# A selective scan with two layer norms and a feed-forward product on eight cores: the work ahead of the first scan, dealt out again between GpSimd and VectorE

### Which function is being tuned?

```python
def attn(x, x_proj_w, dt_proj_w, dt_proj_b, A_log, D_param):      # x: 8 x 2048 x 2048
    x_dbl = einsum('bld,kd->blk', x, x_proj_w)                    # 128 + 16 + 16 columns
    delta_un, Bm, Cm = x_dbl[..., :128], x_dbl[..., 128:144], x_dbl[..., 144:]
    delta = softplus(einsum('blr,dr->bld', delta_un, dt_proj_w) + dt_proj_b)
    A = -exp(A_log)
    delta_a_exp = exp(einsum('bld,dn->bldn', delta, A))
    delta_b_x = einsum('bld,bln,bld->bldn', delta, Bm, x)
    # along l: state = delta_a_exp * state + delta_b_x;  y = sum_n state * C
    return y + x * D_param
def ffn(x, weight, scale):
    out = einsum('bln,nk->blk', x, weight) * scale
    ...                                                           # norm, tanh, clipping by row
x = layernorm(x + attn(x, ...))
x = layernorm(x + ffn(x, ...))
```

### What does the change do?

- `u` of tiles 0 and 1 moves from VectorE to GpSimd: tile 0 ahead of GpSimd's diagonals, tile 1 after its first three. VectorE goes to its two diagonals at once.
- The projection weights are loaded in quarters, each issued ahead of its quarter of x; TensorE waits for each. The last quarter of x comes in two halves.
- SyncE transposes tile 1's u after the loads of `C_rep`.
- Of C's three diagonals only the first is made ahead of GpSimd's products; the others follow at steps 2 and 4.
- The separate semaphore `u_h` is gone; `xpw_in` becomes four, and `xh` is new.

```diff
--- before.py
+++ after.py
@@ -28,7 +28,7 @@
 RD = 1.0 / DM
 
 SEMS = (
-    "const_in", "xpw_in", "dtw_in", "wc0", "wc1", "xq0", "xq1", "xq2",
+    "const_in", "xpw0", "xpw1", "xpw2", "xpw3", "xh", "dtw_in", "wc0", "wc1", "xq0", "xq1", "xq2",
     "xq3", "bct_in",
     "bc_scr", "ut0", "ut1", "ut2", "rt_in", "et0", "et1", "w0", "w1",
     "out_st", "memsets",
...
@@ -171,11 +171,6 @@
 def mean_last(dt):
 
     return max(107 + dt, NP * dt + 17)
-
-
-def tile_u(j):
-
-    return ("u_h", j + 1) if j < 2 else ("u", j - 1)
 
 
 def gth(k):
@@ -347,9 +342,9 @@
             e.dma_start(out=out[:], in_=in_).then_inc(S["const_in"], 16)
         s.sync_bc(e, 0)
         s.sync_ut(e, 0)
-        s.sync_ut(e, 1)
         for p in GP:
             s.sync_crep(e, 0, p)
+        s.sync_ut(e, 1)
         for k in range(NK):
             c, st = divmod(k, STEPS)
             j, p = divmod(k, NP)
@@ -470,7 +465,7 @@
 
     def sync_ut(s, e, j):
         S = s.sem
-        e.wait_ge(S[tile_u(j)[0]], tile_u(j)[1])
+        e.wait_ge(S["u"], j + 1)
         if j >= 3:
             e.wait_ge(S["b_mm"], (j - 2) * NP)
         e.dma_start_transpose(out=s.uT[:, j % 3, :, :],
@@ -517,21 +512,28 @@
 
     def gpsimd_program(s, e):
         S = s.sem
-        e.dma_start(out=s.c_xpw[:], in_=s.xpw_d).then_inc(S["xpw_in"], 16)
         for q in range(4):
+            e.dma_start(out=s.c_xpw[:, q * 4:q * 4 + 4, :],
+                        in_=s.xpw_d[:, q * 4:q * 4 + 4, :]
+                        ).then_inc(S["xpw%d" % q], 16)
             s.gpsimd_x(e, 0, q)
         e.dma_start(out=s.c_dtw[:], in_=s.dtw_d).then_inc(S["dtw_in"], 16)
-        for p in range(NH, NP):
+        s.tile_u(e, 0)
+        for p in range(NH, 5):
             s.diag_b(e, 0, p, S["diag"])
-        for w in range(NTP):
-            s.diag_c(e, 0, w)
+        s.tile_u(e, 1)
+        for p in range(5, NP):
+            s.diag_b(e, 0, p, S["diag"])
+        s.diag_c(e, 0, 0)
         for k in range(NK):
             c, st = divmod(k, STEPS)
             j, p = divmod(k, NP)
             if k > 0 and (k - 1) % NP in GP:
                 s.gpsimd_cmul(e, k - 1)
+            if k in (2, 4):
+                s.diag_c(e, 0, k // 2)
             if p == 4 and j + 2 < NJ:
-                s.tile_u(e, j + 2, S["u"])
+                s.tile_u(e, j + 2)
             if p == 6 and NDT <= j + 2 < NJ:
                 s.gpsimd_carry(e, j + 2)
             for g in range(NKT):
@@ -575,14 +577,17 @@
         S = s.sem
         if c * 4 + q >= 6:
             e.wait_ge(S["d_mm"], (c * 4 + q - 6) * 4 + 4)
-        j = c * NDT + q * 4
+        j = (c * NDT + q * 4) % 24
         xin = s.xT_d.rearrange("(dt p) l -> p dt l", p=128)[
             :, q * 4:q * 4 + 4, c * TL:(c + 1) * TL]
-        e.dma_start(out=s.x_b[:, j % 24:j % 24 + 4, :], in_=xin
+        n = 2 if c == 0 and q == 3 else 4
+        e.dma_start(out=s.x_b[:, j:j + n, :], in_=xin[:, 0:n, :]
                     ).then_inc(S["xq%d" % q], 16)
-
-    def tile_u(s, e, j, done):
-
+        if n < 4:
+            e.dma_start(out=s.x_b[:, j + n:j + 4, :], in_=xin[:, n:4, :]
+                        ).then_inc(S["xh"], 16)
+
+    def tile_u(s, e, j):
         S = s.sem
         c, dt = divmod(j, NDT)
         e.wait_ge(S["sp_ln"], j + 1)
@@ -591,7 +596,7 @@
         if j >= 2:
             e.wait_ge(S["ut%d" % ((j - 2) % 3)], ((j - 2) // 3 + 1) * 16)
         e.tensor_tensor(s.u_b[:, j % 2, :], s.delta[:, j % 3, :],
-                        s.x_slot(j), ALU.mult).then_inc(done, 1)
+                        s.x_slot(j), ALU.mult).then_inc(S["u"], 1)
 
     def gpsimd_carry(s, e, j):
 
@@ -745,10 +750,12 @@
 
     def tensor_program(s, e):
         S = s.sem
-        e.wait_ge(S["xpw_in"], 16)
         for dt in range(NDT):
             if dt % 4 == 0:
+                e.wait_ge(S["xpw%d" % (dt // 4)], 16)
                 e.wait_ge(S["xq%d" % (dt // 4)], 16)
+            if dt == 14:
+                e.wait_ge(S["xh"], 16)
             s.bc_mm(e, 0, dt)
             s.du_mm(e, 0, dt, s.ps_f(0))
         e.wait_ge(S["dtw_in"], 16)
@@ -1137,7 +1144,7 @@
         S = s.sem
         e.wait_ge(S["dpre_mm"], j + 1)
         if j >= 3:
-            e.wait_ge(S[tile_u(j - 3)[0]], tile_u(j - 3)[1])
+            e.wait_ge(S["u"], j - 2)
             e.wait_ge(S["dae"], (j - 2) * NP)
         dt = j % NDT
         e.activation(s.delta[:, j % 3, :], src, AF.Exp, bias=s.c_dtb[:, dt:dt + 1]
@@ -1378,8 +1385,6 @@
             e.tensor_scalar(s.c_diag[:, dt, :], s.eye_b[:],
                             s.c_D1[:, dt:dt + 1], None, ALU.mult
                             ).then_inc(S["diag_d"], 1)
-        for j in range(2):
-            s.tile_u(e, j, S["u_h"])
         for p in range(NH):
             s.diag_b(e, 0, p, S["diag_h"])
         for k in range(NK):
```

More of the change, by code:

```diff
@@ L42 @@
     "a_neg", "diag_d", "diag_h", "diag", "diag_c", "scan", "row", "row_t", "r2",
-    "cmul", "u_h", "u",
+    "cmul", "u",
     "part_mm", "part_ev", "wr0", "wr1", "st_mm",
```

### Where does the old version spend its time?

The page is one execution under the profiler, slowest core; times in us unless marked ns, Lnnn a source line. Parts: engine busy times, 40 slices in busy tenths (PEclk is TensorE's granted clock), DMA queues, the critical chain, the costliest instruction groups (busy, mean ns, idle before and its releaser), DMA issues.

```text
span 1285.3 us, 27617 instructions; the slowest of 8 cores (1274.0 to 1285.3 us)
## 1 busy us (share of the span) xinstructions
PE 940.7 (73%) x8529; PEld 578.0 (45%) x8529; DVE 1190.1 (93%) x615; ACT 989.8 (77%) x1711; POOL 958.3 (75%) x656
## 2 busy tenths in 40 slices
PE   3456666766688996766688997667589998878852
PEld 1344444444445554444454554444355554445421
DVE  1999999999999999999999899999999999999725
ACT  1576766777677899899777698899877798999544
POOL 1976776667986676788996567788997666799932
PEclk9588888888899999888799899888889999998976
DMA  7487788665669974243659875435549965465855
GB/s 109 91 130 142 132 112 152 104 119 97 128 91 201 170 144 83 50 117 79 164 84 169 181 145 91 54 89 120 128 92 165 171 141 104 95 152 147 161 108 157
DMA packets 336430, 159.62 MB, mean 124 GB/s; under 512 B 311216, under 2 KB 319632, under 8 KB 334496
## 3 DMA queue, kind: packets, MB, share of 16 engines
q1 hardware_dynamic: 325680, 133.32, 53.1%
q0 software_dynamic: 10608, 24.55, 11.5%
HBM read 83.29 MB, written 25.23 MB: 84 GB/s over the span
## 4 chain that ended last, share of the span: by engine, by line
DVE 28%; ACT 24%; issue 23%; SPq 8%; POOL 6%; PE 6%; DMA 4%; ACTq 1%; DVEq 0%; POOLq 0%
DVE h L1534 27%; ACT dae_x L1162 11%; ACT dae_x L1160 6%; SPq L485 4%; POOL r_b L722 2%; SPq L440 2%; POOL g L618 2%; PE pa L861 1%; DMA x_b<-xT 1%; PE pb L929 1%; DMA uT<-u_b 1%; ACT delta L1149 1%; SPq L413 1%; DMA w_sl<-wbf 1%; ACT r_b L1199 1%
## 5 line engine op out<-in xcount | busy, mean ns | idle before, releaser
L1534 DVE TENSOR_TENSOR_SCAN h<-dae_x,state,pa 128x1024 bf16<-128x1024 f32 x384 | 862.1, 2321 | 15.1 <-PE pa L861 11.9
L618 POOL TENSOR_TENSOR g<-h,C_rep 128x1024 bf16<-128x1024 bf16 x320 | 678.0, 2126 | 231.7 <-DVE h L1534 223.4
L861 PE MATMUL pa<-diagB,uT 128*128 128x128 bf16 x4096 | 357.0, 232 | 257.8 <-DVE h L1534 236.1
L1160 ACT ACTIVATE dae_x<-delta,c_A 128x512 f32<-128x512 bf16 x512 | 367.2, 717 | 203.0 <-DVE h L1534 202.4
L861 PEld LDWEIGHTS pa<-diagB,uT 128*128 128x128 bf16 x4096 | 272.8, 103 | 446.4 <-issue 433.2
L1162 ACT ACTIVATE dae_x<-delta,c_A 128x511 f32<-128x511 bf16 x512 | 361.8, 707 | 0.0
L1534 DVE TENSOR_TENSOR_SCAN h<-dae_x,pa 128x1024 bf16<-128x1024 f32 x128 | 281.1, 2263 | 4.9 <-PE pa L861 4.4
L929 PE MATMUL pb<-r_b,w_sl 128*128 128x512 bf16 x768 | 199.1, 381 | 8.5 <-DMA w_sl<-wbf 8.5
L821 PE MATMUL pb<-g,eye_b 128*128 128x512 bf16 x320 | 134.3, 420 | 15.1 <-ACT r_b L1199 11.5
L823 PE MATMUL pb<-g,eye_b 128*128 128x512 bf16 x320 | 133.3, 416 | 0.0
L840 PE MATMUL pb<-diagC,hT 128*128 128x128 bf16 x1536 | 132.0, 235 | 0.8 <-DMA hT<-h 0.8
(11 more groups left out here) (176 smaller groups left out, 783.3 us busy)
## 6 DMA issues: line engine op xcount, KB each, us to landing
w_sl<-wbf SPq DMA_DIRECT2D x64, 512.0 KB, 4.4
x_b<-xT POOLq DMA_DIRECT2D x16, 512.0 KB, 9.2
wbf<-wsw POOLq DMA_DIRECT2D x16, 512.0 KB, 6.3
out<-r_b SPq DMA_DIRECT2D x8, 1024.0 KB, 4.3
C_rep<-bcscr SPq DMA_DIRECT2D x20, 256.0 KB, 4.4
out<-r_b POOLq DMA_DIRECT2D x4, 1024.0 KB, 5.7
hT<-h SPq DMA_TRANSPOSE x192, 3.5
out<-diagB SPq DMA_DIRECT2D x4, 512.0 KB, 5.2
```

What stands on the lines that cost most here:

```text
L618: e.tensor_tensor(s.g[:, g % NG, :, :], s.h[:, p, :, :], s.C_rep[:, GP.index(p), :, :], ALU.mult).then_inc(S["cmul"], 1)
L861: mm = e.matmul(s.ps_b[:, k % 2, n, tb * 128:(tb + 1) * 128], s.uT[:, j % 3, tb, :], s.diagB[:, p, tb, n, :], start=True, stop=True, skip_ ...
L1160: e.activation(s.dae_x[:, k % 3, 0, :], s.delta[:, j % 3, :], AF.Exp, scale=s.c_A[:, n:n + 1])
L1534: e.tensor_tensor_scan(s.h[:, p, :, :].rearrange("p n t -> p (n t)"), s.dae_x[:, k % 3, :, :].rearrange("p n t -> p (n t)"), s.ps_b[:, k % ...
```

### How fast was the old version?

| | |
|---|---|
| time, median of 3 runs | 1290.77 us (1289.91 to 1291.6) |
| the profiled execution's own time | 1286.83 us |
| its span on the slowest core (core 0) | 1285.3 us |
| spans of the eight cores | 1274.0 to 1285.3 us |
| busy: VectorE, ScalarE, GpSimd, TensorE | 93%, 77%, 75%, 73% of the span |
| scans: count, total | 384 of 862.1 us and 128 of 281.1 us |

### What was expected?

The prediction took VectorE's successive scans to bound the steady state; -4.2 for the order of work and -0.3 for the loads gave -4.5, less 0.7 for collisions -3.8, so 1287.0 us, range 1283.5 to 1290.5.

### Did it help?

New time over old: 0.9944, so faster.

| | before | changed |
|---|---|---|
| median, 8 runs each beside one another | 1289.59 us (1286.18 to 1291.6) | 1282.16 us (1278.44 to 1285.4) |
| ratio, 95% interval | | 0.9944 (0.9928 to 0.9961) |
| profiled execution, slowest core's span | 1285.3 us | 1278.5 us |
| mean span of the eight cores | 1281.7 us | 1274.8 us |
| VectorE busy | 93% | 93% |

A later comparison of the same two kernels gave a ratio of 0.9972 (0.9958 to 0.9986): 1282.47 against 1286.56 us.

A forecast was written before the change was run, and what follows sets the result against it.

The forecast's parts named there:

- the term for the loads: Loads at the start: last quarter of x lands as before, four products follow instead of eight; 0 to 1 us, 0.3 summed.
- the 0.7 us taken off for collisions: GpSimd's two moved diagonals delay the first weight cast, and transposes behind casts are already slow; 0.7 us of gain lost.
- The scans pass on an earlier start, one to one: VectorE's scans: starting the first earlier ends the kernel earlier, unless a later wait swallows it.
- The way to 1294 us: Second cast falls on tile 2's transpose, landing 14 us later; scans stop about 8 us; chance of slower 0.08.
- The order of work is worth 4.2 us: Before the first scan: VectorE makes only diagonals, ending near 37.7 instead of 41.71, u ready earlier; chain 4.2 us shorter.

### Why was the prediction wrong in size, and where it was right by luck?

The main cause of the measured outcome: the first scan starts 5.0 us earlier (40.8 to 35.8 us in the mean of the eight cores), and VectorE's chain of 512 scans, 1164.5 us before and 1165.0 after, passes it on to the end, to within about 1 us. With the first scan made three times over in the changed kernel, a delay of 4.8 us, the mean span of the cores came back to 1281.1 us against 1280.8 before.

What failed: the term for the loads (0.3 us for a measured 1.4), the 0.7 us taken off for collisions that cost nothing here, and a range that held no scatter of the slowest core (2.4 us, its cause open).

- *The scans pass on an earlier start, one to one.* Right. The forecast took off 0.7 us for memory transfers that would collide. In the changed kernel they cost less than before, not more: the transpose of tile 3's u still follows a weight cast (by 0.8 us on the slowest core), but landed after at most 10.2 us instead of up to 14.6, and where before three cores stood still for 1.5 to 3.9 us within the first 110 us, now none did. Over all 512 scans the two are equal (+0.5 us, with 2 to 3 us between cores). The way to 1294 us, a transpose of u so late that the scans stop for 8 us, did not come about in the changed kernel, but it can happen: with the order of work changed and the loads left as before, one core stood still for 8.0 us, for a transpose of 17.24 us, and its execution took 1291.44 us. What makes such a transpose take 10 us in one execution and 17 in another was not tried.
- *The order of work is worth 4.2 us.* Near in size, by luck: with this part alone the first scan started 3.6 us earlier and the mean span fell by 3.6 us. The path was wrong. The forecast carried the old 5.76 us of VectorE's two diagonals over and took them as what sets the first scan. They took 3.3 us: the first began ahead of GpSimd's u and took 1.23 us, the second stood beside the u and took 2.18, against 2.92 each beside GpSimd's diagonals. But the scan did not profit. It now waited for u: 1.93 us on GpSimd, within the 1.15 to 2.1 allowed for it, then 2.7 us from its end to the first product by way of the transpose, then 1.2 us of products. From B and C landed to the first scan it is 6.2 us instead of 9.8 (forecast 5.8). VectorE stood idle for 2.9 of them. The two errors nearly cancelled. The Trainium skill, SBUF — State Buffer, "SBUF: two separate sides", says that GpSimd and VectorE's operations with two SBUF inputs hold a shared port pair as an exclusive lock, whole instruction by whole instruction. By that rule diagonals of 1.23 and 1.9 us in turns would take 3.1 us each, an estimate from the two durations; the traces show 2.92 and 2.87, close to it, and the diagonal that began ahead of the u was not stretched, the u was.
- *The loads are worth 0 to 1 us, 0.3 in the sum.* This is the term that was mis-sized: they are worth 1.3 us alone and 1.4 together with the rest. The last part of x landed at about the same time (26.1 us before, 25.7 after, on core 0), but four products followed it instead of eight, at 0.32 us each: 1.3 us. The fear was that TensorE, stopping between the parts, would do the last products at its slow pace. That happened on seven of eight cores when the last quarter came whole (on three of them from the third quarter on): on one of them TensorE waited 1.59 us, its granted clock was 0.57 in the next 4 us, and products started every 0.54 us instead of 0.32. B and C were read 0.9 us later than before the change (28.7 against 27.8 in the mean). With the halves it was rare, 3 of 40 cores, and the first scan came 2.0 to 2.3 us earlier than with the quarter whole, 1.2 us of it the four products fewer. A longer wait does not always bring it: one core waited 2.65 us and kept its pace. The Trainium skill, TensorE: Matmul & The Clock Gate, "Part 1: The HAM clock gate", says that the half rate is the default and that activity releases it. The pace in the trace agrees: before, on core 0, products started every 0.54 us from 17.1 us on and every 0.32 us from 20.8 us on, though the profile's clock column says 1.00 for both stretches.
- *The sum and the range.* The start gave 5.0 us, not 4.5: 1.1 more by the loads, 0.6 less by the order of work; and the 0.7 us taken off for collisions was not lost. That makes 1285.8 us from the 1290.77 us of the forecast, inside the range: the mis-sized terms alone would not have put it outside. The measured 1282.16 us lies 3.6 us lower; 1.2 us of it is that before came to 1289.59 us with more runs. Compared anew, the changed kernel took 1282.47 us and before 1286.56 us, and the mean span of the cores differed by 4.3 us. The 2.4 us beyond the start in the first comparison are therefore not the change's, as far as this shows: they stood behind the last scan, 76.3 us before and 74.0 after in one execution each, where six further executions, one of the changed kernel and five of variants, gave 74.9 to 76.9 us in the mean of their cores, and single cores 71.6 to 82.0. What makes one core's end 5 us longer than another's was not tried and stays open. The range left no room for it: a range for the slowest of eight such cores has to hold the scatter of a median of a few runs, about 3 us here, beside the error of the mechanism.
- *C's diagonals spread between the products.* The forecast gave them nothing, and they gave nothing: with all three ahead of the products again the kernel took 1281.23 us, ratio 0.9953 to before.

### What carries over to other kernels?

Before a chain that is bound by one engine, a microsecond saved reaches the end nearly in full (here to within about 1 us over 512 scans); follow the whole chain to its first instruction anew after the change, since moving the longest link (two diagonals) lets the next one (u, its transpose, the first product) set the time. Where a load is cut into pieces to start TensorE earlier, what counts is how many products stand behind the last piece and at which clock they run, and the products' own starts in the trace show it, core by core; an earlier first product alone (3 us here) is worth nothing, or less than nothing. When the gain is some tenths of a per cent and the time is the slowest of eight cores, compare the mean of all cores and the marks inside the traces, not two medians.

### What did the runs show of the hardware?

- One wait of 1.59 us for data, with products every 0.32 us before it, was followed by a granted clock of 0.57 over 4 us and products every 0.54 us; on another core of the same execution a wait of 2.65 us was followed by a granted clock of 1.00 and products every 0.32 us. After waits of 0.51 and 1.06 us in the changed kernel (core 0) the last products kept 0.32 us.
- VectorE's 128x1024 diagonal took 1.23 us when it began ahead of GpSimd's u, 2.92 us beside GpSimd's diagonals; GpSimd's took 1.9 us beside VectorE's scans and 2.87 beside VectorE's diagonals. GpSimd's u of 128x512 took 1.15 us beside the scans and 1.9 to 2.1 beside VectorE's diagonals.
- The transposing DMA of a 128x512 tile of u landed 2.4 us after its issue at the start and 17.24 us after it where it was issued 1.1 us behind a weight cast of 512 KB (the kernel with the loads as before, core 2); in the changed kernel, 0.8 us behind such a cast, 10.2 us (core 7).
